# The first tile's layer-0 factors made by TensorE from the gathered rows, and another order of the first two rounds

**Trace summary.** How to read it: one execution, slowest core, us unless ns; L and a number is a source line. 1 busy time by engine, 2 the same in 40 slices (tenths; PEclk the granted TensorE clock), 3 DMA queues, 4 the chain that set the end, 5 groups by cost and what they waited for, 6 DMA issues and landing times.

```text
span 514.5 us, 5149 instructions
## 1 busy us (share of the span) xinstructions
PE 480.1 (93%) x1678; PEld 303.4 (59%) x1678; DVE 450.5 (88%) x412; ACT 260.9 (51%) x316; POOL 403.3 (78%) x241
## 2 busy tenths in 40 slices
PE   0487799999999999999999999999999999999996
PEld 0133466566666667566666667566666667566664
DVE  0476799999999898899999998899999999996991
ACT  0141456465655546564545636554554647554541
POOL 5877299999999897898989798898989584654740
PEclk9998989999999999999999999999999999999999
DMA  7587967765758475756656565756656564250000
GB/s 268 187 282 252 397 219 299 230 251 177 285 148 316 128 235 181 271 194 221 246 168 216 181 231 194 240 212 203 225 154 243 214 236 164 95 232 0 0 2 0
DMA packets 35757, 102.86 MB, mean 200 GB/s; under 512 B 6001, under 2 KB 18545, under 8 KB 27410
## 3 DMA queue, kind: packets, MB, share of 16 engines
q1 hardware_dynamic: 31138, 100.78, 54.3%
q0 software_dynamic: 4096, 1.06, 2.6%
q10 hardware_dynamic: 496, 0.69, 0.4%
HBM read 97.26 MB, written 5.24 MB: 199 GB/s over the span
## 4 chain that ended last, share of the span: by engine, by line
PE 87%; POOL 5%; DMA 4%; issue 2%; SPq 1%; ACT 1%; DVE 0%; DVEq 0%
PE y L595 40%; PE y L588 14%; PE y L607 14%; PE y L589 14%; POOL xg L382 5%; DMA xb<-xx 2%; DMA xg<-in_table,idx 1%; PE top L646 1%; PE top L624 1%; PE top L640 1%; PE y L613 1%; PE top L621 1%; DMA xx<-xg 0%; DMA base<-in_base 0%; PE top L659 0%
## 5 line engine op out<-in xcount | busy, mean ns | idle before, releaser
L389 POOL TENSOR_TENSOR zl<-z,zh 128x1024 fp32r<-128x1024 f32 x108 | 258.4, 2401 | 67.9 <-ACT zh L412 66.7
L498 DVE TENSOR_TENSOR z<-xb,h 128x1024 f32<-128x1024 f32 x209 | 247.8, 1212 | 7.7 <-ACT h L435 5.5
L595 PE MATMUL y<-z,w_whole 128*128 128x512 f32 x512 | 241.8, 599 | 5.6 <-DVE z L498 4.8
L412 ACT ACTIVATE zh<-z 128x1024 fp32r<-128x1024 f32 x113 | 119.6, 1059 | 140.1 <-DVE z L498 132.7
L382 POOL DMA_INDIRECT xg<-in_table,idx x128 | 144.3, 1127 | 28.3 <-issue 27.0
L595 PEld LDWEIGHTS y<-z,w_whole 128*128 128x128 f32 x512 | 96.8, 191 | 86.7 <-issue 72.5
L588 PE MATMUL y<-zh,w_hi 128*128 128x512 f32 x320 | 131.8, 412 | 4.2 <-ACT zh L412 4.2
L607 PE MATMUL y<-zl,w_hi 128*128 128x512 f32 x320 | 133.9, 508 | 0.0
L589 PE MATMUL y<-zh,w_lo 128*128 128x512 f32 x320 | 125.4, 392 | 0.0
L607 PEld LDWEIGHTS y<-zl,w_hi 128*128 128x128 f32 x320 | 60.6, 189 | 49.8 <-issue 42.6
L588 PEld LDWEIGHTS y<-zh,w_hi 128*128 128x128 f32 x320 | 60.1, 188 | 24.0 <-issue 6.5
(11 more groups left out here) (48 smaller groups left out, 122.1 us busy)
## 6 DMA issues: line engine op xcount, KB each, us to landing
xb<-xx SPq DMA_DIRECT2D x64, 1024.0 KB, 6.6
xs<-xx SPq DMA_DIRECT2D x31, 512.0 KB, 5.4
xy<-xx SPq DMA_DIRECT2D x32, 256.0 KB, 5.2
xx<-xg SPq DMA_DIRECT2D x31, 128.0 KB
xg<-in_table,idx POOLq DMA_INDIRECT x128, 4.0
z<-in_w_split SPq DMA_DIRECT2D x1, 1280.0 KB, 7.1
wt<-in_wt SPq DMA_DIRECT2D x2, 512.0 KB, 8.8
xx<-xg SPq DMA_DIRECT2D x31, 32.0 KB
```

Of the source, the lines that this page charges most:

```text
L389: pool.tensor_tensor(zl_of(layer, t, g), z_of(layer, t, g), zh_of(layer, t, g).bitcast(F32), ALU.subtract).then_inc(s_zl_pool, 1)
L412: act.activation(zh_of(layer, t, g), z_of(layer, t, g), ACT.Copy).then_inc(s_zh, 1)
L498: dve.tensor_tensor(z_of(layer, t, g), many, one.unsqueeze(1).broadcast_to([P, GC, N]), ALU.mult).then_inc(s_z, 1)
L595: step = pe.matmul(acc, w_whole[:, n, j, :], zs[:, j, :], start=opens and j == 0, stop=ends and j == GC - 1)
```

**Old kernel.**

| | before |
|---|---|
| median of 3 runs | 514.44 us (513.97 to 515.4) |
| the profiled execution's own time | 516.33 us |
| its span in the trace | 514.5 us |
| TensorE (PE) busy | 480.1 us, 93% |
| VectorE (DVE) busy | 450.5 us, 88% |
| GpSimd (POOL) busy | 403.3 us, 78% |
| ScalarE (ACT) busy | 260.9 us, 51% |
| mean granted TensorE clock | 0.993 of full |

**Reference program.**

```python
x0 = h = e                      # (512, 32, 16): one gathered row per sample and field
for i in range(3):
    z = (x0[:, :, None, :] * h[:, None, :, :]).reshape(B, F * G, E)   # all pairs of rows
    y = relu(einsum('oc,bce->boe', W[i], z) + b[i][None, :, None])    # 128 outputs
    keep, h = (y[:, :64], y[:, 64:]) if i < 2 else (y, y)
    xs.append(keep)
z = sum(concatenate(xs, axis=1), axis=2)                              # (512, 256)
h = relu(concatenate([z, dense_ctx], axis=1) @ W_top1 + b_top1)
h = relu(h @ W_top2 + b_top2)
y = h @ W_top3
```

**Change tried.** A 0/1 matrix `pick` (128 x 640) is loaded ahead of the weights. ScalarE spreads it into six 128 x 512 matrices; TensorE multiplies each with `xg` of tile 0 (4 products of 128 columns per matrix), which gives the six factors of layer 0 of tile 0 in PSUM. ScalarE copies four of them to `xy` and `xs`; two are read by VectorE out of PSUM. The reads of `xy` and `xs` from DRAM for tile 0 are gone; the four window loads of tile 0 are issued in one go behind its store, and the loads of the dense network's weights stand behind the loads of tile 2. The products without use are 7, ahead of the first layer-0 product, and the 3 behind layer 0 are gone. In round 0 layer 0 of tile 1 comes after six groups of layer 1 and not four, in round 1 layer 0 of tile 2 after six items and not first.

```diff
-WARM_PRODUCTS, KEEP_WARM_PRODUCTS = 4, 3
+WARM_PRODUCTS = 7
...
-FIRST_PATTERNS = {0: (1, 1, 1, 1, 0, 0, 1, 1, 1, 1), 1: (0, 0, 1, 1, 1, 2, 1, 2, 1, 2, 1, 2, 1, 2, 1, 2, 2, 2)}
+FIRST_PATTERNS = {0: (1, 1, 1, 1, 1, 1, 0, 0, 1, 1), 1: (1, 1, 1, 2, 1, 2, 0, 0, 1, 2, 1, 2, 1, 2, 1, 2, 2, 2)}
...
+        def pick_of(part):
+            return z[:, 4 + part // GC, part % GC, :]
+        spread_to = (h[2][:, :], top[:, :], z_psum[:, 0, :], z_psum[:, 1, :], y[1][:, :], y[2][:, :])
+        spread_copies = ((0, xy[:, 0, 0, :]), (1, xy[:, 0, 1, :]), (4, xs[:, 0, 2, :]), (5, xs[:, 0, 3, :]))
...
+            sp.dma_start(pick, t_["pick"]).then_inc(s_pick, 16)
             (the loads of the weights)
-            (the loads of the dense network's weights)
             store_x(0)
-            load_pairs(0)
-            load_windows(0, 0)
-            load_windows(0, 1)
-            store_x(1)
-            load_windows(0, 2)
-            load_pairs(1)
-            load_windows(0, 3)
-            store_x(2)
-            load_pairs(2)
-            for k in range(LOADS):
-                load_windows(1, k)
+            sp.wait_ge(s_xx, 64)
+            for k in range(LOADS):
+                load_windows(0, k)
+            store_x(1)
+            load_pairs(1)
+            load_windows(1, 0)
+            store_x(2)
+            load_windows(1, 1)
+            load_pairs(2)
+            load_windows(1, 2)
+            load_windows(1, 3)
+            (the loads of the dense network's weights)
...
+            act.wait_ge(s_pick, 16)
+            for part in range(len(spread_to)):
+                first, inner = (16 * part, 0) if part < 2 else (part - 2, COPIES)
+                at = pick[:, :, first:first + 1]
+                fields = bass.AP(at.tensor, at.offset, [list(at.ap[0]), [ROWS, COPIES], [1, FIELDS], [inner, COPIES]])
+                act.activation(pick_of(part).rearrange("p (j i q) -> p j i q", j=COPIES, q=COPIES), fields,
+                               ACT.Copy).then_inc(s_picked, 1)
...
             store_back(act, 0)
-            act.wait_ge(s_xx, 64)
-            load_others(act, 0, 0)
+            for part, to in spread_copies:
+                act.wait_ge(s_spread, part + 1)
+                act.activation(to, spread_to[part], ACT.Copy).then_inc(s_spread_copied, 1)
...
+                if (layer, t) == (0, 0):
+                    dve.wait_ge(s_spread, 4)
+                    dve.wait_ge(s_spread_copied, (2, 4)[g])
+                    many = (z_psum[:, :, :], xs[:, 0, GC:2 * GC, :])[g]
+                    one = xy[:, 0, 0, :]
...
+            def spread(part):
+                for j in range(COPIES):
+                    step = pe.matmul(spread_to[part][:, j * P:(j + 1) * P], pick_of(part)[:, j * P:(j + 1) * P],
+                                     xg[:, 0, :], start=True, stop=True)
+                step.then_inc(s_spread, 1)
+
+            pe.wait_ge(s_picked, len(spread_to))
+            warm_up()
+            pe.wait_ge(s_xg[0], 16 * GATHERS)
+            for part in range(len(spread_to)):
+                spread(part)
             pe.wait_ge(s_w_ready, 4)
-            pe.wait_ge(s_dense_weights, 16 * 7)
-            pe.wait_ge(s_xx, 64)
-            warm_up(WARM_PRODUCTS)
```

More of the change, by code:

```diff
@@ L229, in cin_tower @@
         stage_rest = stage_all[:, GC * len(SPLITS) + L0_CHUNKS:GC * len(SPLITS) + L0_CHUNKS + 2, :]
+        pick = z[:, Z_SLOTS - 1, :, :].rearrange("p c n -> p (c n)")[:, 0:COPIES * ROWS].rearrange(
+            "p (j r) -> p j r", r=ROWS)
         s_ids = sem("s_ids")
@@ L239, in cin_tower @@
         s_xx = sem("s_xx")
+        s_pick = sem("s_pick")
+        s_picked = sem("s_picked")
+        s_spread = sem("s_spread")
+        s_spread_copied = sem("s_spread_copied")
         s_xrest = [sem(f"s_xrest{k}") for k in range(2)]
@@ L327, in load_pairs @@
                 load_copies(sp, t, 0)
-                if t:
-                    load_others(sp, t, 0)
+                load_others(sp, t, 0)
                 load_others(sp, t, 1)
@@ L347, in _ @@
             sp.dma_start(w_whole[:, L0_GROUPS:len(WHOLES), :, :], t_["w_whole"]).then_inc(s_weights, 16)
+            store_x(0)
+            sp.wait_ge(s_xx, 64)
[9 more added lines that the diff above has]
+            load_windows(1, 3)
             for dst, src in ((wt1[:, :, :], t_["wt1"]), (wt1_dense[:, :], t_["wt1_dense"]), (wt2[:, :, :], t_["wt2"]),
@@ L351, in _ @@
                 sp.dma_start(dst, src).then_inc(s_dense_weights, 16)
-            store_x(0)
-            load_pairs(0)
-            load_windows(0, 0)
-            load_windows(0, 1)
-            store_x(1)
-            load_windows(0, 2)
-            load_pairs(1)
-            load_windows(0, 3)
-            store_x(2)
-            load_pairs(2)
-            for k in range(LOADS):
-                load_windows(1, k)
             for r in range(TILES):
@@ L381, in gather @@
                     pool.wait_ge(s_xx, 64 * (t - X_SLOTS + 1))
+                if i == 0 and t == X_SLOTS:
+                    pool.wait_ge(s_spread, len(spread_to))
                 pool.indirect_dma_start(
@@ L443, in dense_relu @@
                 act.wait_ge(s_top[layer], bt + 1)
+                act.wait_ge(s_dense_weights, 16 * 7)
                 width, b = ((HID1, bt1), (HID2, bt2))[layer]
@@ L457, in _ @@
             act.activation(w_rest[:, :], stage_rest[:, 0, :], ACT.Copy).then_inc(s_w_hi, 1)
-            act.wait_ge(s_dense_weights, 16 * 7)
             act.wait_ge(s_xg[0], 16 * GATHERS)
             store_back(act, 0)
-            act.wait_ge(s_xx, 64)
-            load_others(act, 0, 0)
+            for part, to in spread_copies:
+                act.wait_ge(s_spread, part + 1)
+                act.activation(to, spread_to[part], ACT.Copy).then_inc(s_spread_copied, 1)
             for r, place in PLACES:
@@ L487, in make_z @@
                     dve.wait_ge(s_zl_dve, COUNT_ZL[layer, t, g] - 1)
-                if layer == 0:
-                    dve.wait_ge(s_xs[t % 2][g], 16 * (2 - g) * (t // 2 + 1))
+                if (layer, t) == (0, 0):
[3 more added lines that the diff above has]
+                    one = xy[:, 0, 0, :]
+                elif layer == 0:
+                    dve.wait_ge(s_xs[t % 2][g], 16 * (2 - g) * (t // 2 + t % 2))
                     many = xs[:, t % 2, GC * g:GC * g + GC, :]
@@ L501, in multiply_rest @@
             def multiply_rest(t):
-                dve.wait_ge(s_xrest[t % 2], 16 * (t // 2 + 1))
+                if t:
+                    dve.wait_ge(s_xrest[t % 2], 16 * (t // 2 + t % 2))
+                else:
+                    dve.wait_ge(s_spread_copied, 2)
                 dve.tensor_tensor(xy[:, t % 2, 1, :], xy[:, t % 2, 1, :], xy[:, t % 2, 0, :],
@@ L558, in _ @@
                 item = item_at(r, place)
+                if item and item[:2] == (0, 0) and item[2] == 0:
+                    multiply_rest(0)
                 if item:
                     make_z(*item)
-                    if item[0] == 0 and item[2] == L0_GROUPS - 1:
+                    if item[0] == 0 and item[1] and item[2] == L0_GROUPS - 1:
                         multiply_rest(item[1])
@@ L617, in dense_first @@
                 pe.wait_ge(s_sum01, TPB * (bt + 1))
+                if not bt:
+                    pe.wait_ge(s_dense_weights, 16 * 7)
                 if bt:
@@ L661, in dense_products, with warm_up @@
                 step.then_inc(s_top[layer], 1)
[L663 to L667, removed]
+            def warm_up():
+                for _ in range(WARM_PRODUCTS):
+                    pe.matmul(y[0][:, :], pick_of(0)[:, 0:P], pick_of(0), start=True, stop=True)
+            def spread(part):
[8 more added lines that the diff above has]
+                spread(part)
             pe.wait_ge(s_w_ready, 4)
-            pe.wait_ge(s_dense_weights, 16 * 7)
-            pe.wait_ge(s_xx, 64)
-            warm_up(WARM_PRODUCTS)
             for r, place in PLACES:
@@ L680, in _ @@
                     multiply_rest(t)
-                    if t == 0:
-                        warm_up(KEEP_WARM_PRODUCTS)
                 if (bt := dense_first_due(r, place)) is not None:
@@ L722 @@
     rest[q < 2, 1] = w0[i % 16 + 16, i % 16][q < 2]
+    pick = (f[None, None, :] == i[:, None, None]) & (np.arange(COPIES)[None, :, None] == q[:, None, None])
     take_rounded = np.array([1, -1, 0, 0])[q]
@@ L736 @@
         "base": give("base", base),
+        "pick": give("pick", pick.astype(np.float32)),
         "w0_front": give("w0_front", front),
```

**Outcome.** Change in run time: +0.34%.

The changed kernel takes 515.66 us (median of 18 runs, 514.22 to 517.51), the kernel before beside it 514.38 us (512.38 to 516.41). The ratio is 1.0034, 95% interval 1.002 to 1.0048: the change costs 1.3 us by the medians and 1.7 us by the ratio, where a gain of 4 us had been forecast.

What follows compares the result with a forecast made beforehand. TensorE was taken to bound the kernel from about 64 us to the end. Three savings of 12.3 us less 8.5 us of costs gave a gain near 4 us: 510.3 us expected, range 506.5 to 514.3.

Steps and rivals of the forecast that it cites:

- TensorE bounds the kernel behind 64 us: From about 64 us to the end TensorE hardly has a gap, so TensorE time saved earlier reaches the end in full.
- The turn into round 1: Round 1 opens with layer 1: h1, z, zh in a row cost 4 us idling, 1.5 us half speed; start 1 us.
- Round 0: VectorE's ten z and five subtractions exceed TensorE's own work, and the keep-warm products are gone: about 2 us lost.
- The wait for layer 0 of tile 1: Layer 0 of tile 1 comes two groups later: 3.85 us of wait and about 1.5 us of half-speed products go, 5.3 us.
- The wait for layer 1 of tile 1: Layer 1 of tile 1 finds its windows loaded: 2.40 us of wait and about 1.7 us of half speed go, 4.1 us.
- Tile 0: At the start, spreading products take about 5.4 us and layer 0 ends near 27.1 us, not 29.98: 2.9 us won.
- The other side as forecast: Warming late or without effect, spreading and round 0 at half speed, gathers of tiles 1, 2 delayed: near 518 us; slower 0.10.

**Why the prediction was wrong.**

**The main cause of the slower time is the new order of rounds 0 and 1.** With the order alone the kernel took 518.28 us against 513.95 us; with the spreading alone (its warming products and the late loads of the dense weights with it) 513.93 us. Both together took 515.66 us. The order moves a wait of TensorE to the turn into round 1 and makes VectorE's work longer by some 10 us.

"Lost" below is the time up to an instant less the steady pace of TensorE's useful products begun by then.

**That TensorE bounds the kernel behind 64 us, so that every earlier loss taken away reaches the end: this step failed, for the new order.** TensorE started layer 1 of tile 1 1.8 us earlier when it wrote to another PSUM bank (515.48 us), and ran at full speed behind the turn when products without use filled its idle time there (515.46 us); both leads were gone 35 us later. VectorE bounds that stretch: with three of its subtractions per tile nearly removed in tiles 0 to 3 the changed kernel took 513.87 us, 1.8 us less, and the kernel before so treated 514.19 us, unchanged within the uncertainty. The late VectorE makes ScalarE late, which empties layer 1's bank late, and TensorE waits 0.7 us at 114 and again at 143 us; in the relieved kernel both waits are gone. VectorE's busy share doesn't show this, as it was 24.75 of 25 us from 75 to 100 us in both kernels. Nor was it the 3.09 us that VectorE stood still at the turn, waiting for h1: from 44 to 160 us it was idle 4.6 us in all, and 4.0 us before. Its operations with both inputs in SBUF took longer beside GpSimd's subtractions, about 8 us in that stretch against 1 us before. That is read from the traces; no run took this stretching away by itself.

**The turn into round 1, priced at 4 us of idling, 1.5 us of half speed and 1 us of start: too small.** The changed kernel's trace shows 5.92 us of idling. The chain h1, z, zh took 3.8 us, as said; the 2.1 us more are the wait for ScalarE to read the previous tile out of the bank, which in the old order is covered by layer 0 of tile 2. TensorE lost 7.8 us from 48 to 64 us, where the three terms together gave 6.5 us, and another 2.7 us up to 160 us, of which the relief of VectorE took 2.2 us away.

**Round 0, priced at 2 us for VectorE's work and the missing keep-warm products: about right.** From 28 to 52 us TensorE lost 8.3 us in the changed kernel and 7.7 us in a second trace of the kernel before (the same code up to the turn, with three of VectorE's subtractions per tile nearly removed behind it), although a wait of 1 us in that stretch had gone; the rest grew by about 1.6 us. The first groups of round 0 ran at half speed behind an idle time of 3.76 us (2.90 us for four instructions, 1.88 at full).

**The wait for layer 0 of tile 1, counted as 5.3 us to be won: it went away, but it was mostly a loss of one execution.** The profiled execution of before took 516.33 us, 1.95 us above the median, and had a wait of 3.85 us there with a group at half speed behind. In that second trace the wait was 0.98 us and the group ran at full speed, so some 1 us was there to win. The granted clock, averaged over an execution, says the same: of 52 executions of the kernel before, five at a clock of 1.000 had a median of 512.86 us, thirty at 0.996 or 0.997 lay near 513.8 us, sixteen at 0.993 at 514.93 us, and one at 0.990 took 516.82 us. The profiled one had 0.993. The losses of a late execution were taken off the median of all.

**The wait for layer 1 of tile 1, 4.1 us: it went away**, as the windows were there, but in the new order the turn's idle time stands in its place. Counted to 72 us TensorE lost 39.1 us in the changed kernel and 39.4 us in the second trace of the kernel before: at that point the change is worth nothing.

**Tile 0, 2.9 us: right in kind, 2.1 us measured** (layer 0 ended at 28.42 us, not 30.48). The 24 spreading products took 5.5 us, as said. The gathered rows were there at 15.20 us, 2.3 us earlier than before, but the 7 warming products ran until about 18.7 us and the spreading waited for them; they start on `pick` and ScalarE's 4.83 us of copying. Fewer of them weren't tried. And tile 0 counts only in the new order: there the spreading is worth 2.6 us (518.28 to 515.66 us), in the old one 0.0 us by the medians, since layer 1 of tile 1 there hangs on the gathers of tile 2, their store and the window loads.

**The other side as forecast, 518 us: partly what happened, and not what cost the time.** The warming products did end late and round 0 did start at half speed. The spreading ran at full speed (1.05 us for 8 instructions of 128 columns). The four window loads issued in one go seem to delay tile 1's gathers, as feared: its rows are stored at 30.79 us, and at 26.88 us in the kernel with the spreading and the old order, where two of these loads come first. Nothing waited for it: VectorE waited 0.31 us for tile 1's factors. The slowness came from the turn and from VectorE behind it.

What stays open: how much of the 1.7 us that the order costs beside the spreading would be left with another bank, filled idle time and a relieved VectorE together; how much of VectorE's lateness is the stretching; and what makes executions of one kernel at one clock differ by 3 us (511.28 to 514.52 us at 0.993 with the spreading alone).

**What to carry to other kernels.**

Where two engines are both busy nearly all the time, the second one can bound a stretch after a change that didn't touch its work: look at both before a wait is moved, compare the length of its operations as well as its idle time, and ask of the new turn which buffer has to be emptied, and by whom, as well as which data has to be made. A wait in one trace is a sample: if the profiled execution lies above the median and the waits hang on DMA, subtract nothing from the median before a second trace has shown the wait again. Work done early is worth something only if what comes next hangs on it and not on a longer chain beside it.

**What the runs showed of the hardware.**

VectorE's operations with both inputs in SBUF were stretched when a subtraction of GpSimd, which reads SBUF, ran at the same time. The z of layer 0 (`xs` times `xy`) takes 1.2 us alone and took 3.72 us in the run with another bank, where it began beside a subtraction of GpSimd; in the changed kernel two took 4.85 us from 60.83 us on, with a GpSimd subtraction of 2.42 us at 61.03 us. Beside a gather of GpSimd it kept its 1.22 us (at 42.84 us in the changed kernel). A z with one input in PSUM (`xb` times `h`) kept 1.21 to 1.22 us from 50 to 160 us. The new order put layer 0 of tile 2 beside GpSimd's subtractions, and the relative position of the engines persisted: the subtraction of the rest took 2.6 us at 87, 116, 144 and 173 us. VectorE's groups from 100 to 300 us, in the changed kernel:

```profile
L526 DVE TENSOR_TENSOR z<-xb,h 128x1024 f32<-128x1024 f32 x91 | 108.0, 1212 | 1.5 <-ACT h L450 1.3
...
L539 DVE TENSOR_TENSOR zrest<-xy,zrest 64x512 fp32r<-64x512 f32 x7 | 17.7, 2534 | 0.8 <-ACT zrest L433 0.5
```

and in the kernel before:

```profile
L508 DVE TENSOR_TENSOR zrest<-xy,zrest 64x512 fp32r<-64x512 f32 x7 | 9.5, 1360 | 2.5 <-ACT zrest L418 2.4
```

The same subtraction, 0.69 us alone, took 2.53 us on average and 1.36 us before. In the same stretch the z of layer 0 went the other way, 1.34 us on average before and 1.22 us after. The Trainium skill, page "SBUF — State Buffer", section "Who interferes with whom", says that a VectorE instruction with two SBUF inputs contends with a GpSimd instruction that reads SBUF, and one with at most one SBUF input, outside the two-port modes, does not; these durations agree, 3.72 us for 1.2 us beside a GpSimd operation of 2.4 us. It wasn't isolated by a run of its own.

TensorE's granted clock fell from its upper level (2.4 GHz) to the lower (1.2 GHz) around the idle time of 3.8 us behind layer 0 of tile 0 (0.82 of full from 28 to 35 us) and around that of 5.9 us at the turn (0.52 from 55 to 60 us). Filling the second kept the clock up (1.00) and moved the time by 0.2 us only: where another engine set the pace, the low clock cost next to nothing.
